# Expert gate and up product with the weights stationary, staged by GpSimd, instead of moving

## The chip, the cores and the metric

The kernel runs on one core of a Trainium2 chip. The metric is the device time of one execution in microseconds; the kernel before takes 1613.21 us as the median of three runs (1612.98 to 1614.73). TensorE (PE, with its weight loads shown as PEld), VectorE (DVE), ScalarE (ACT), GpSimd (POOL) and SyncE (SP) each work through an instruction stream of their own and meet at semaphores.

## The reference, cut to what matters

A cross attention over 16 batches of 512 rows, and then a mixture of experts on all 8192 rows. The part that is changed is the inner product of each expert. In float32, with D = 256, F = 128 and 16 experts, two of which are chosen for each row:

```python
for each expert e:                       # wg, wu: 256 x 128; wd: 128 x 256
    y = silu(xf @ wg) * (xf @ wu) @ wd
    routed += y * c[:, e]                # c is nonzero for the two chosen experts of a row
out = x + routed + shared                # shared: one more such net for every row
```

The kernel doesn't multiply every row with every expert. Rows are scattered into one list per expert, and the lists are cut into tiles of 128 rows.

## The kernel before, in words

The kernel has three stages. The attention stage fills the first two thirds. In its last part the rows are scattered by GpSimd (indirect DMAs, line 560) into the DRAM buffer expert_in. The expert stage (what this change is about) works on 144 tiles of 128 rows, each of one expert, whose number stands in tile_expert and is known only at run time. The last stage adds the shared net and gathers each row's two results (GpSimd's indirect DMAs, line 643).

The expert stage is a pipeline over a tile counter i, the same on TensorE, VectorE and ScalarE: `ewalk` writes the first 24 steps out, runs five passes of a loop with 24 steps in its body (BODY), and writes the last 6 steps out. In step i, in this order:

- TensorE multiplies tile i-2 with its gate and up weights (line 1192, reached from estep, writing scoreP), turns the input rows of tile i (two transposes, line 1410, writing turnP), multiplies the hidden values of tile i-4 with Wd (line 1192, writing pvP or outP), and turns the hidden values of tile i-3 (line 1423, writing scoreP).
- ScalarE takes the tanh of tile i-2's gate (line 824), copies tile i's turned input out of PSUM (line 828), issues the store of tile i-5's result (line 833) and copies tile i-4's result out of PSUM (line 841).
- VectorE makes tile i-2's hidden values in two instructions (lines 1091 and 1094) and copies tile i-3's turned hidden values out of PSUM (line 1102).
- SyncE loads the rows of the tiles eight ahead (line 463, a loop with 8 steps in its body).
- GpSimd does nothing in this stage: after the last scatter it waits until all results are stored.

In the gate and up product the rows are the stationary operand (128 x 128, xinT) and the weights move past them (256 columns: gate and up side by side). The result lies with rows on the partitions, so the hidden values have to be turned (line 1423 and the copy of line 1102) before they can be the stationary operand of the product with Wd. A float32 product is two passes on TensorE, each a weight load and a matmul, so a product over the two halves of D is four; a transpose is one.

The expert's number is loaded into a register of TensorE with value_load (`know`, line 1384), one or two of them a step: two ahead of the first step of each loop pass, two in that step, one in each other step. The loads stand in the same instruction stream as the matmuls. In the rows of the trace the buffers are named by what they are cut from: qT holds xinT, xnT holds etanh, ehid and ehidT, work and mem hold the two halves of the gate and up weights, memT holds Wd, work holds yout, and mem holds xin.

Of the kernel before, what the change touches and what calls it, by code (L numbers as in the profile page):

```python
# [5 lines left out]
P = 128  # L6
# [43 lines left out]
def xattn_moe_kernel(nc, x, ctx_1024, Wq, bq, Wk, bk, Wv, bv, Wo, bo, Wr, Wg, Wu, Wd, Sg, Su, Sd, out):  # L50
# [52 lines left out]
    with ExitStack() as ctx:  # L103
# [106 lines left out]
        def reuse(of, n):  # L210
# [28 lines left out]
        etanh, ehid, ehidT = (xnT[:, 0, 0:2 * P].rearrange("p (q n) -> p q n", q=2),  # L239
                              xnT[:, 0, 2 * P:4 * P].rearrange("p (q n) -> p q n", q=2),  # L240
                              xnT[:, 1, 0:2 * P].rearrange("p (q n) -> p q n", q=2))
# [6 lines left out]
        ehTP = [scoreP[:, 512 * i:512 * i + 512] for i in range(2, 4)]  # L248
# [62 lines left out]
        s_eturnc = sem("expert_rows_copied")  # L311
        s_gu = sem("gate_up_done")
        s_eact = sem("expert_tanh")
        s_eh = sem("expert_hidden_step")
        s_ehT = sem("expert_hidden_turned")
        s_ehTc = sem("expert_hiddenT_copied")
# [315 lines left out]


# [15 lines left out]
        def _(act):  # L649
# [167 lines left out]
            def estep(i, r):  # L817
                if live(i, 2, MT):
                    q = r % 2
                    act.wait_ge(s_gu, i - 1)  # L820
                    if since(i, 4):

                        act.wait_ge(s_eh, i * 2 - 6)
                    nc.scalar.activation(etanh[:, q, :], guP[q][:, 0:F], ACT.Tanh, scale=0.5).then_inc(s_eact, 1)  # L824
# [51 lines left out]
        def _(dve):  # L876
# [206 lines left out]
            def estep(i, r):  # L1083
                if live(i, 2, MT):
                    q = r % 2
                    g, u = guP[q][:, 0:F], guP[q][:, F:2 * F]
                    dve.wait_ge(s_eact, i - 1)
                    if since(i, 4):

                        dve.wait_ge(s_ehT, i - 3)  # L1090
                    nc.vector.scalar_tensor_tensor(out=ehid[:, q, :], in0=etanh[:, q, :], scalar=1.0, in1=g,  # L1091
                                                   op0=ALU.add, op1=ALU.mult).then_inc(s_eh, 1)
                    dve.wait_ge(s_eh, i * 2 - 3)
                    nc.vector.scalar_tensor_tensor(out=ehid[:, q, :], in0=ehid[:, q, :], scalar=0.5, in1=u,
                                                   op0=ALU.mult, op1=ALU.mult).then_inc(s_eh, 1)
                if live(i, 3, MT):
                    q = (r - 3) % 2
                    dve.wait_ge(s_ehT, i - 2)
                    if since(i, 5):

                        dve.wait_ge(s_ydone, i - 4)
                    nc.vector.tensor_copy(ehidT[:, q, :], ehTP[q][:, 0:P]).then_inc(s_ehTc, 1)

# [76 lines left out]
        def _(pe):  # L1180
# [206 lines left out]
            def estep(i, r):  # L1387
                if r == 0:

                    expert.clear()  # L1390
                    know(i, r, 2)
                    know(i, r, 4)
                if live(i, 2, MT):
                    q = r % 2
                    e_gu = expert[r - 2]
                    pe.wait_ge(s_eturnc, i - 1)
                    if since(i, 4):

                        pe.wait_ge(s_eh, i * 2 - 6)
                    product(guP[q][:, 0:2 * F], [(xinT[:, q, k, :], Wgu_sb[k][:, bass.ds(e_gu, 1), :]) for k in range(DC)]).then_inc(s_gu, 1)  # L1400

                if r < BODY - 1:
                    know(i + 1, r + 1, 2)
                    know(i + 1, r + 1, 4)
# [7 lines left out]
                if live(i, 4, MT):  # L1412
                    q = r % 2
                    pe.wait_ge(s_ehTc, i - 3)
                    if since(i, 6):
                        pe.wait_ge(s_y, i - 5)
                    product(yP[q][:, 0:D], [(ehidT[:, q, :], Wd_sb[:, bass.ds(expert[r - 4], 1), :])]).then_inc(s_ydone, 1)
                if live(i, 3, MT):
                    q = (r - 3) % 2
                    pe.wait_ge(s_eh, i * 2 - 4)  # L1420
                    if since(i, 5):
                        pe.wait_ge(s_ehTc, i - 4)
                    pe.transpose(ehTP[q][:, 0:P], ehid[:, q, :], ident[:]).then_inc(s_ehT, 1)  # L1423
# [76 lines left out]
```

## Time and profile before

| what | us |
|---|---|
| median of three runs | 1613.21 |
| the profiled execution's own time | 1610.84 |
| its span | 1609.1 |
| expert stage, first gate and up product to that of tile 142 | 1154.42 to 1410.63 |

The span is the profiler's; 1.7 us of the execution's time lie around it. The profiled execution is 2.4 us shorter than the median. Over the span TensorE is busy 93%, VectorE 81%, ScalarE 52% and GpSimd 45%. These are averages over three stages with different limits: in the expert stage VectorE is busy under half of the time and GpSimd not at all.

### The profile page before, as it was taken

To read this page: it belongs to the slowest core of one execution; us is meant where nothing else is said; L and a number is where in the kernel's file an instruction comes from. 1 tells how busy PE (TensorE), PEld (TensorE's weight loads), DVE (VectorE), ACT (ScalarE), POOL (GpSimd) and SP (SyncE) were. 2 spreads that over 40 slices of the span, in tenths; PEclk is the share of its full clock that TensorE was granted. 3 is DMA by queue.
4 is the path that set the end of the run, shared out by engine and by line. 5 is a ranking of instruction groups with operands and counts; after the bars stand their busy time and mean duration, and the time that the engine had idled before them with its cause. 6 is when DMAs were issued, how large, how long until landed. Compare 5 with 4: busy or idle time off the path is not lost.

```text
span 1609.1 us, 30329 instructions
## 1 busy us (share of the span) xinstructions
PE 1496.9 (93%) x8549; PEld 1161.0 (72%) x8550; DVE 1299.2 (81%) x2247; ACT 842.4 (52%) x1609; POOL 716.5 (45%) x930
## 2 busy tenths in 40 slices
PE   6799999999999999999999999986499999989997
PEld 4477877878777787777877778776377777756664
DVE  0999999999999999999999999993444444458877
ACT  3456666665656666666656666653155555521111
POOL 3234354655546555565555655545400000047775
PEclk9899999999999999999999999997699999999999
DMA  5001102012020120211202112024554444334444
GB/s 167 1 1 54 55 14 68 28 55 82 14 68 28 54 81 14 68 38 44 81 14 68 54 31 64 19 61 128 160 159 144 145 145 150 124 91 134 145 134 147
DMA packets 111584, 126.02 MB, mean 78 GB/s; under 512 B 10296, under 2 KB 103279, under 8 KB 111471
## 3 DMA queue, kind: packets, MB, share of 16 engines
q1 hardware_dynamic: 77230, 71.08, 14.5%
q0 software_dynamic: 12352, 33.59, 6.8%
q10 hardware_dynamic: 21888, 19.93, 3.7%
q8 instruction: 61, 1.00, 0.3%
q14 instruction: 53, 0.43, 0.1%
HBM read 78.42 MB, written 46.14 MB: 77 GB/s over the span
## 4 chain that ended last, share of the span: by engine, by line
PE 50%; issue 27%; DVE 18%; POOL 2%; ACT 2%; DVEq 1%; DMA 1%; SPq 0%; ACTq 0%; POOLq 0%
PE scoreP L1192 22%; PE pvP L1282 7%; PE outP L1192 5%; DVE work L1004 5%; PE pvP L1192 4%; PE turnP L1192 4%; DVE work L1015 3%; DVE best L1010 3%; DVE work L967 3%; PE turnP L1235 2%; PE turnP L1410 2%; PE turnP L1276 1%; POOL expert_in L560 1%; PE scoreP L1423 1%; PE turnP L1439 1%
## 5 line engine op out<-in xcount | busy, mean ns | idle before, releaser
L1282 PE MATMUL pvP<-probT,mem 128*128 128x128 f32 (+1 forms) x3328 | 427.0, 276 | 0.0
L1282 PEld LDWEIGHTS pvP<-probT,mem 128*128 128x128 f32 (+1 forms) x3328 | 404.9, 193 | 3.8 <-ACT probT L757 0.2
L1192 PE MATMUL scoreP<-memT,qT 128*128 128x512 f32 (+1 forms) x1024 | 356.0, 500 | 1.7 <-ACT work L734 1.7
L1010 DVE MAX8 best<-work 128x8 f32<-128x1601 f32 x192 | 349.8, 1822 | 9.4 <-DVE work L1004 3.0
L569 POOL TENSOR_TENSOR work<-work 128x1024 f32<-128x1024 f32 (+1 forms) x128 | 220.5, 1744 | 218.0 <-ACT work L768 216.4
L1192 PEld LDWEIGHTS scoreP<-memT,qT 128*128 128x128 f32 x1024 | 188.5, 189 | 146.7 <-issue 123.1
L643 POOL DMA_INDIRECT work<-expert_out,gidx x128 | 126.4, 987 | 327.9 <-issue 308.5
L1015 DVE MATCH_REPLACE8 work<-best,work 128x1601 f32<-128x1601 f32 x128 | 231.8, 1811 | 0.4 <-issue 0.4
L757 ACT ACTIVATE probT<-turnP 128x512 f32<-128x512 f32 (+1 forms) x256 | 124.8, 515 | 142.9 <-PE turnP L1276 142.8
L1091 DVE SCALAR_TENSOR_TENSOR xnT<-xnT,scoreP 128x128 f32<-128x128 f32 x144 | 41.4, 288 | 141.9 <-ACT xnT L824 141.9
L993 DVE MAX8 best<-work 128x8 f32<-128x1601 f32 x64 | 115.9, 1811 | 47.8 <-ACT work L734 47.6
L560 POOL DMA_INDIRECT expert_in<-xn,slot_i x128 | 129.4, 1011 | 45.4 <-issue 31.7
L1276 PE MATMUL turnP<-ident,work 128*128 128x128 f32 (+1 forms) x832 | 123.7, 275 | 17.1 <-POOL work L569 17.1
L731 ACT ACTIVATE work<-scoreP,rowc 128x1024 f32<-128x1024 f32 x64 | 71.3, 1115 | 124.7 <-PE scoreP L1192 120.1
L1276 PEld LDWEIGHTS turnP<-ident,work 128*128 128x128 f32 (+1 forms) x832 | 99.7, 142 | 27.7 <-POOL work L569 18.0
L1004 DVE MATCH_REPLACE8 work<-best,work 128x1601 f32<-128x1601 f32 x64 | 115.9, 1811 | 0.0
L967 DVE MATCH_REPLACE8 work<-best,work 128x1601 f32<-128x1601 f32 x64 | 115.9, 1811 | 0.0
L1192 PE MATMUL scoreP<-mem,Sgu_sb 128*128 128x512 f32 x256 | 112.8, 593 | 0.8 <-ACT mem L854 0.8
L768 ACT ACTIVATE work<-work,negmax 128x1601 f32<-128x1601 f32 x64 | 103.7, 1620 | 10.9 <-DVE work L967 10.8
L774 ACT ACTIVATE work<-work,negmax 128x1601 f32<-128x1601 f32 x64 | 104.2, 1627 | 5.0 <-ACT logit L745 1.9
L1192 PE MATMUL scoreP<-work,qT 128*128 x288 | 88.5, 390 | 8.2 <-issue 6.2
L824 ACT ACTIVATE xnT<-scoreP 128x128 f32<-128x128 f32 x144 | 40.0, 278 | 92.4 <-PE scoreP L1192 92.4
(169 smaller groups left out, 2282.6 us busy)
## 6 DMA issues: line engine op xcount, KB each, us to landing
mem<-in_ctx_dram SPq DMA_DIRECT2D x16, 1536.0 KB
mem<-expert_in SPq DMA_DIRECT2D x144, 128.0 KB, 2.0
expert_out<-work ACTq DMA_DIRECT2D x144, 128.0 KB, 1.7
res<-in_x_dram SPq DMA_DIRECT2D x16, 512.0 KB, 7.1
out_dram<-res SPq DMA_DIRECT2D x15, 512.0 KB, 3.2
expert_in<-xn,slot_i POOLq DMA_INDIRECT x128, 2.4
memT<-in_L_ffn_Wd_dram SPq DMA_DIRECT2D x2, 1024.0 KB, 8.2
work<-expert_out,gidx POOLq DMA_INDIRECT x128, 2.8
```

What stands on the lines that cost most here:

```text
L560: nc.gpsimd.indirect_dma_start(out=expert_in[:, :], out_offset=bass.IndirectOffsetOnAxis(ap=slot_i[:, q, n, k:k + 1], axis=0), in_=xn2[:, ...
L569: nc.gpsimd.tensor_tensor(prob[:, a:z], prob[:, a:z], rest[:, j % 2, a:z], ALU.subtract).then_inc(s_masked, 1)
L643: nc.gpsimd.indirect_dma_start(out=gath[:, h * TPB + r, k, :], out_offset=None, in_=expert_out[:, :], in_offset=bass.IndirectOffsetOnAxis( ...
L757: nc.scalar.activation(probT[0:r, g[0]:g[-1] + 1, :], src[0:r, 0:len(g) * P].rearrange("p (c n) -> p c n", n=P), ACT.Copy).then_inc(s_turn ...
L967: nc.vector.match_replace(rest[:, q, :], best[:, q, 8 * ROUNDS - 8:8 * ROUNDS], rest[:, q, :], GONE).then_inc(s_last, 1)
L993: nc.vector.max(best[:, q, 0:8], score[:, q, :]).then_inc(s_topk, 1)
L1004: nc.vector.match_replace(rest[:, q, :], best[:, q, 0:8], score[:, q, :], GONE).then_inc(s_topk, 1)
L1010: nc.vector.max(b8, rest[:, q, :]).then_inc(s_topk, 1)
L1015: nc.vector.match_replace(rest[:, q, :], b8, rest[:, q, :], GONE).then_inc(s_topk, 1)
L1192: mm = pe.matmul(to, lhsT, rhs, start=(n == 0), stop=(n == len(terms) - 1))
L1276: mm = pe.transpose(to[0:rows(c), n * P:(n + 1) * P], prob[:, c * P:c * P + rows(c)], ident[:])
L1282: mm = pe.matmul(pvP[:, h * P:(h + 1) * P], mem[0:rows(c), mq, c, h * P:(h + 1) * P], probT[0:rows(c), c, :], start=(c == 0), stop=(c == S ...
```

## The change

The rows become the moving operand (128 columns) and the weights the stationary one. The stationary operand is no longer taken from a place in the weights that depends on the expert: GpSimd copies the tile's gate and up weights (two copies of 128 x 256) to one of two fixed places (`staged`, in the buffer xn), with a value_load of its own for each tile. It may copy for tile i when the gate and up product of tile i-2 is done, and TensorE's product for tile i waits for the copies. The result has the hidden dimension on the partitions, so that the hidden values are the stationary operand of the product with Wd as they are: the turn of the hidden values, VectorE's copy of them and two semaphores are gone, and the product with Wd comes one step earlier, for tile i-3. TensorE needs the expert's number only for Wd; at the first step of a loop pass it loads one ahead and one in the step.

```diff
+            def stage(i, q):
+                if since(i, 2):
+                    pool.wait_ge(s_gu, i - 1)
+                pool.sem_inc(s_held["pool"], 1)
+                e = pool.value_load(tile_expert[0:1, bass.ds(i, 1)], min_val=0, max_val=E - 1)
+                for k in range(DC):
+                    nc.gpsimd.tensor_copy(staged[:, q, k, :], Wgu_sb[k][:, bass.ds(e, 1), :]).then_inc(s_staged, 1)
+            pool.wait_ge(s_plan, TILES_PLANNED)
+            pool.wait_ge(s_late, LATE_LOADS * 16)
+            pool.wait_ge(s_rowc, B * 2)
+            for i in range(RING):
+                stage(i, i % 2)
+            with pool.Fori(1, MT // RING) as p:
+                for r in range(RING):
+                    stage(p * RING + r, r % 2)
...
# VectorE, estep
                     if since(i, 4):
-                        dve.wait_ge(s_ehT, i - 3)
+                        dve.wait_ge(s_ydone, i - 3)
...
-                if live(i, 3, MT):
-                    q = (r - 3) % 2
-                    dve.wait_ge(s_ehT, i - 2)
-                    if since(i, 5):
-                        dve.wait_ge(s_ydone, i - 4)
-                    nc.vector.tensor_copy(ehidT[:, q, :], ehTP[q][:, 0:P]).then_inc(s_ehTc, 1)
...
# TensorE, estep
-                    know(i, r, 2)
-                    know(i, r, 4)
+                    know(i, r, 3)
...
                     pe.wait_ge(s_eturnc, i - 1)
+                    pe.wait_ge(s_staged, i * 2 - 2)
...
-                    product(guP[q][:, 0:2 * F], [(xinT[:, q, k, :], Wgu_sb[k][:, bass.ds(e_gu, 1), :]) for k in range(DC)]).then_inc(s_gu, 1)
+                    for w in range(2):
+                        mm = product(guP[q][:, w * P:(w + 1) * P],
+                                     [(staged[:, q, k, w * F:(w + 1) * F], xinT[:, q, k, :]) for k in range(DC)])
+                    mm.then_inc(s_gu, 1)
...
-                if live(i, 4, MT):
-                    q = r % 2
-                    pe.wait_ge(s_ehTc, i - 3)
-                    if since(i, 6):
-                        pe.wait_ge(s_y, i - 5)
-                    product(yP[q][:, 0:D], [(ehidT[:, q, :], Wd_sb[:, bass.ds(expert[r - 4], 1), :])]).then_inc(s_ydone, 1)
                 if live(i, 3, MT):
                     q = (r - 3) % 2
                     pe.wait_ge(s_eh, i * 2 - 4)
                     if since(i, 5):
-                        pe.wait_ge(s_ehTc, i - 4)
-                    pe.transpose(ehTP[q][:, 0:P], ehid[:, q, :], ident[:]).then_inc(s_ehT, 1)
+                        pe.wait_ge(s_y, i - 4)
+                    product(yP[q][:, 0:D], [(ehid[:, q, :], Wd_sb[:, bass.ds(expert[r - 3], 1), :])]).then_inc(s_ydone, 1)
```

On TensorE, in the loop of the expert stage, one step read from its product with Wd to the value_load, before (scoreP<-work,qT and scoreP<-mem,qT are the gate and up product, scoreP<-ident,xnT the turn of the hidden values; a row of a product stands for both of its passes; ISA and REGISTER_ALU are register work):

```order
L1192 REGISTER_ALU [waits expert_out_copied,expert_hiddenT_copied]
L1192 MATMUL pvP<-memT,xnT 128x256
L1420 REGISTER_ALU
L1423 MATMUL scoreP<-ident,xnT 128x128 [waits expert_hiddenT_copied,expert_hidden_step]
L1399 ISA [waits expert_rows_copied]
L1192 ISA [waits expert_hidden_step]
L1192 MATMUL scoreP<-work,qT 128x256
L1192 REGISTER_ALU
L1192 MATMUL scoreP<-mem,qT 128x256
L1384 ISA
L1384 TENSOR_LOAD probT
L1384 ISA x2
```

The same stretch of TensorE's loop in the changed kernel (scoreP<-qT,xn is the gate and up product, with the staged weights xn as stationary operand; line 1393 is the value_load):

```order
L1425 REGISTER_ALU
L1201 ISA [waits expert_out_copied,expert_hidden_step]
L1201 MATMUL pvP<-memT,xnT 128x256
L1404 ISA [waits expert_rows_copied]
L1407 REGISTER_ALU [waits expert_gate_up_staged]
L1201 MATMUL scoreP<-qT,xn 128x128 [waits expert_hidden_step]
L1201 MATMUL scoreP<-qT,xn 128x128 x3
L1393 ISA
L1393 TENSOR_LOAD probT
L1393 ISA x2
```

The turn of the hidden values is gone, the wait for the staged weights stands ahead of the gate and up product, and that product is four products of 128 columns where it was two of 256. The two transposes of line 1410 (line 1421 now) follow behind the last row in both.

On GpSimd, behind the last scatters of the attention stage and ahead of its wait for the stored results, nothing stood before. In the loop of the changed kernel one tile is this (xn<-work and xn<-mem are the two copies):

```order
L637 ISA [waits gate_up_done]
L637 TENSOR_LOAD probT
L637 ISA x2
L639 ISA
L639 COPY xn<-work 128x256
L639 REGISTER_ALU
L639 COPY xn<-mem 128x256
```

The wait for the product two tiles back stands ahead of the value_load, so the value_load and both copies lie between that product and the one that needs them.

## Rows read from the trace of the kernel before

**Rows 1.** The page: the span, and the shares of the chain that ended last.
```profile
span 1609.1 us, 30329 instructions
PE 50%; issue 27%; DVE 18%; POOL 2%; ACT 2%; DVEq 1%; DMA 1%; SPq 0%; ACTq 0%; POOLq 0%
```

**Rows 2.** Expert stage by loop pass: us, each engine's busy us (instructions), granted clock, DMA share, GB/s.
```profile
1154.42:1191.98 37.56, 36.53 (x194) 30.41 (x194) 16.89 (x65) 21.38 (x65) 0.00 (x0) 0.96 0.56 166
...
1235.91:1279.18 43.27, 40.98 (x217) 31.96 (x217) 18.71 (x72) 22.71 (x72) 0.00 (x0) 1.00 0.48 146
...
1322.33:1366.85 44.52, 42.18 (x216) 33.43 (x217) 18.80 (x72) 22.75 (x72) 0.00 (x0) 0.96 0.46 142
...
sum 256.21, PE 244.28 PEld 192.84 DVE 110.53 ACT 135.06 POOL 0.00; mean PE 40.71 PEld 32.14 DVE 18.42 ACT 22.51 POOL 0.00
```

**Rows 3.** PE in order of time, a tile of the written-out steps: start, duration, line, tiles.
```profile
1161.39 0.27 PE L1423 MATMUL scoreP<-ident,xnT 128*128 128x128 f32 x1
1161.50 0.60 PE L1192 MATMUL scoreP<-work,qT 128*128 x2
1161.93 0.59 PE L1192 MATMUL scoreP<-mem,qT 128*128 x2
1162.36 0.38 PE L1410 MATMUL turnP<-ident,mem 128*128 128x128 f32 x2
1162.58 0.60 PE L1192 MATMUL pvP<-memT,xnT 128*128 x2
1163.02 0.27 PE L1423 MATMUL scoreP<-ident,xnT 128*128 128x128 f32 x1
```

**Rows 4.** All engines in order of time, a tile inside a loop pass.
```profile
1383.12 0.59 PE L1192 MATMUL scoreP<-mem,qT 128*128 x2
1383.50 0.20 PEld L1410 LDWEIGHTS turnP<-ident,mem 128*128 128x128 f32 x2 [0.19 <-issue]
...
1383.84 0.28 ACT L824 ACTIVATE xnT<-scoreP 128x128 f32<-128x128 f32 x1 [0.52 <-PE scoreP L1192]
...
1384.15 0.29 DVE L1091 SCALAR_TENSOR_TENSOR xnT<-xnT,scoreP 128x128 f32<-128x128 f32 x1 [0.82 <-ACT xnT L824]
...
1384.47 0.29 DVE L1094 SCALAR_TENSOR_TENSOR xnT<-xnT,scoreP 128x128 f32<-128x128 f32 x1
...
1384.59 0.39 ACT L841 ACTIVATE work<-pvP 128x256 f32<-128x256 f32 x1 [0.20 <-PE pvP L1192]
...
1384.80 0.59 PE L1192 MATMUL scoreP<-mem,qT 128*128 x2
```

**Rows 5.** PE in order of time, where a loop pass begins.
```profile
1234.10 0.27 PE L1423 MATMUL scoreP<-ident,xnT 128*128 128x128 f32 x1
1235.91 0.69 PE L1192 MATMUL scoreP<-work,qT 128*128 x2 [1.54 <-issue]
...
1237.78 0.41 PE L1410 MATMUL turnP<-ident,mem 128*128 128x128 f32 x2 [0.74 <-issue]
```

**Rows 6.** PE in order of time: 36 passes of 128 columns, each with its own weight load.
```profile
1107.75 4.18 PE L1282 MATMUL pvP<-probT,mem 128*128 128x128 f32 x36
```

**Rows 7.** POOL's groups, shapes apart: names, count, busy us, mean ns, idle before.
```profile
L599 POOL TENSOR_TENSOR cum<-cum,logit 128x16 f32<-128x16 f32 x64 | 14.2, 222 | 5.9 <-POOL logit L595 1.7
L531 POOL TENSOR_TENSOR xn<-xn 128x256 f32<-128x256 f32 x16 | 11.7, 732 | 1.3
L623 POOL COPY cum<-cum 128x16 f32<-128x16 f32 x16 | 3.1, 196 | 0.0
L501 POOL TENSOR_SCALAR_AFFINE_SELECT ident<-ident 128x128 f32<-128x128 f32 x1 | 0.3, 305 | 0.0
```

**Rows 8.** POOL in order of time: its last scatter.
```profile
1146.38 2.02 POOL L560 DMA_INDIRECT expert_in<-xn,slot_i  x1 [0.30 <-issue]
```

**Rows 9.** DVE in order of time, the end of the expert stage.
```profile
1414.63 0.29 DVE L1094 SCALAR_TENSOR_TENSOR xnT<-xnT,scoreP 128x128 f32<-128x128 f32 x1
...
1416.07 0.29 DVE L1102 COPY xnT<-scoreP 128x128 f32<-128x128 f32 x1 [0.95 <-PE scoreP L1423]
```

More of the change, by code:

```diff
@@ L238, in xattn_moe_kernel @@
         xinT = qT[:].rearrange("p c t -> p (c t)")[:, 0:2 * D].rearrange("p (q c n) -> p q c n", q=2, c=DC)
-        etanh, ehid, ehidT = (xnT[:, 0, 0:2 * P].rearrange("p (q n) -> p q n", q=2),
-                              xnT[:, 0, 2 * P:4 * P].rearrange("p (q n) -> p q n", q=2),
-                              xnT[:, 1, 0:2 * P].rearrange("p (q n) -> p q n", q=2))
+        etanh, ehid = (xnT[:, 0, 0:2 * P].rearrange("p (q n) -> p q n", q=2),
+                       xnT[:, 0, 2 * P:4 * P].rearrange("p (q n) -> p q n", q=2))
+        staged = xn[:].rearrange("p (q c) f -> p q (c f)", q=2).rearrange("p q (c f) -> p q c f", c=DC)
         flat_probT = probT[:].rearrange("p c n -> p (c n)")
@@ L247, in xattn_moe_kernel @@
         guP = [scoreP[:, 512 * i:512 * i + 512] for i in range(2)]
-        ehTP = [scoreP[:, 512 * i:512 * i + 512] for i in range(2, 4)]
         yP = [pvP, outP]
@@ L311, in xattn_moe_kernel @@
         s_eturnc = sem("expert_rows_copied")
+        s_staged = sem("expert_gate_up_staged")
         s_gu = sem("gate_up_done")
@@ L823, in estep @@
                         act.wait_ge(s_eh, i * 2 - 6)
-                    nc.scalar.activation(etanh[:, q, :], guP[q][:, 0:F], ACT.Tanh, scale=0.5).then_inc(s_eact, 1)
+                    nc.scalar.activation(etanh[:, q, :], guP[q][:, 0:P], ACT.Tanh, scale=0.5).then_inc(s_eact, 1)
                 if live(i, 0, MT):
@@ L1085, in estep @@
                     q = r % 2
[L1086 removed]
+                    g, u = guP[q][:, 0:P], guP[q][:, P:2 * P]
                     dve.wait_ge(s_eact, i - 1)
                     if since(i, 4):
[L1090 removed]
+                        dve.wait_ge(s_ydone, i - 3)
                     nc.vector.scalar_tensor_tensor(out=ehid[:, q, :], in0=etanh[:, q, :], scalar=1.0, in1=g,
@@ L1390, in estep @@
                     expert.clear()
-                    know(i, r, 2)
-                    know(i, r, 4)
+                    know(i, r, 3)
                 if live(i, 2, MT):
                     q = r % 2
-                    e_gu = expert[r - 2]
                     pe.wait_ge(s_eturnc, i - 1)
+                    pe.wait_ge(s_staged, i * 2 - 2)
                     if since(i, 4):
                         pe.wait_ge(s_eh, i * 2 - 6)
-                    product(guP[q][:, 0:2 * F], [(xinT[:, q, k, :], Wgu_sb[k][:, bass.ds(e_gu, 1), :]) for k in range(DC)]).then_inc(s_gu, 1)
+                    for w in range(2):
+                        mm = product(guP[q][:, w * P:(w + 1) * P],
+                                     [(staged[:, q, k, w * F:(w + 1) * F], xinT[:, q, k, :]) for k in range(DC)])
+                    mm.then_inc(s_gu, 1)
                 if r < BODY - 1:
-                    know(i + 1, r + 1, 2)
-                    know(i + 1, r + 1, 4)
+                    know(i + 1, r + 1, 3)
                 if live(i, 0, MT):
```

2 lines of the change are left out of this document (removed).

## The prediction

> **What bounds the kernel now.** I read the page's chain first, then the expert stage pass by pass, then single tiles. The reader is to see in the chain [rows 1] that half of the end-setting time is TensorE's own work and 27% is "issue", time in which an engine waits for nothing but its own instruction stream. The stage that the change touches runs from 1154.42 to 1410.63, 256.2 us for 142 tiles or 1.80 us a tile, and TensorE is busy for 244.3 of them [rows 2]. VectorE is busy 110.5 and ScalarE 135.1, so a VectorE instruction less is worth nothing by its length. GpSimd is idle throughout.
>
> A single tile of the written-out steps shows TensorE's work without a gap [rows 3]: gate and up start at 1161.50 and 1161.93, the transposes at 1162.36, the product with Wd at 1162.58, the turn of the hidden values at 1163.02, and one turn starts 1.63 us after the other. By start to start that is 0.86 for gate and up, 0.22 for two transposes, 0.44 for Wd and 0.11 for the turn. One pass of 256 columns takes 0.215, one of 128 takes 0.11.
>
> Inside the loop the same work takes more. A pass of 24 tiles takes 43.27 us [rows 2]. Where it begins TensorE stands still twice, 1.54 us before the first product and 0.74 before the transposes [rows 5]; without these 2.28 a tile takes 40.99/24 = 1.71. The tile of [rows 4] has 1.68 (1383.12 to 1384.80), and its transposes' weight load waited 0.19 for "issue": here the stream of register work and the value_load, not the array, sets the pace. VectorE's second instruction ends at 1384.76, well before it is needed, so the hidden values are no bound.
>
> **The change part by part.** TensorE's array: the turn goes, 0.11 a tile. Gate and up become eight passes of 128 columns with eight weight loads, where there were four of each. Such a stream is in the attention stage: 36 passes in 4.18 us, with 0.27 for the last [rows 6], so (4.18 - 0.27)/35 = 0.112 each. Eight are 0.89, against 0.86. The array's floor is 0.89 + 0.22 + 0.44 = 1.55. The Trainium skill has a rule that speaks against this edit ("TensorE: Matmul & The Clock Gate", section "Back-to-back issue gap"): with a load for each matmul the spacing is set by both, about 81 ns at 128 columns where the columns alone give 56. An estimate by that page is 25 ns for each of four added pairs, 0.1 us a tile or 14 us in all off the gain. The row decides against it: 2 x 0.112 - 0.215 = 0.01 for each pair.
>
> TensorE's instruction stream: one value_load costs half of 1237.78 - 1235.91, since two lie between gate and up and the transposes there [rows 5]: 0.94 at most. Of the 1.68 us of a loop tile that leaves 0.74 for the other 5 register rows and 9 pairs of load and matmul. The change leaves 4 register rows and makes 12 pairs. If pairs are free in the stream, the tile needs 0.94 + 4 x 0.148 = 1.53; if all 14 cost alike (0.053), 0.94 + 16 x 0.053 = 1.79. I take the low end, about the array's 1.55, since 36 pairs in a row never hold up an array that needs 0.112 for each [rows 6]; the high end is a rival.
>
> GpSimd: the copies have no row of their size. A one-input COPY of 16 columns takes 196 ns and a one-input AFFINE_SELECT of 128 columns 305, so 0.97 ns a column and 0.43 us for 256; a two-input TENSOR_TENSOR of 256 columns takes 732 [rows 7], the upper end. Below, half of the slope would give 0.31. I take 0.43, the nearest kind. A page of the Trainium skill ("GPSIMD Engine Reference", section 3.1) puts two-input work at 2.6 cycles an element and a body of few operations at the port's 1.03; by it the copy would be an estimated 0.40, which leaves the sum as it is.
>
> The new wait: GpSimd may start tile i when product i-2 is done, and product i waits for it. The ring for two tiles is: the product 0.89; 0.16 until its end is reported (group end 1162.52 against the next start 1162.36 [rows 3]); 0.13 until the waiting engine starts (1383.71 to 1383.84 [rows 4]); the value_load at TensorE's price, 0.94; two copies 0.86; 0.13 back. That is 3.11, 1.56 a tile. It is level with the array's 1.55, with no slack, and queued behind this wait on TensorE stand the value_load, the transposes and the product with Wd, for which ScalarE and VectorE wait. So I take 1.58. The bounds of the ring: with 0.31 a copy 1.44; with 0.73 a copy 1.86.
>
> The product with Wd, one step earlier, waits for the hidden values of tile i-3 and for ScalarE's copy of tile i-5's result. Its turn on the array comes 0.22 + 0.44 + 0.89 + 0.22 = 1.77 us after the array is done with tile i-3's gate and up (two transposes, Wd, the next gate and up, two transposes). In [rows 4] that is done at 1383.12 + 0.43 = 1383.55; the hidden values end at 1384.76, 1.21 later, and the copy of line 841 ends at 1384.98, 1.43 later. With 0.13 to start they fit by 0.43 and 0.21. If that cover is gone, each 0.1 costs 0.1 a tile.
>
> Where a pass begins, one value_load less stands before the first product (1.54 - 0.94 = 0.60 is left) and one less behind it (0.74 goes but for 0.05). That saves 1.63. GpSimd's own loop begins anew every eight tiles. No row shows what that costs it: between nothing and, by the gap that is left for TensorE, 0.60, which on 17 occasions would be 10 us. A tile leaves GpSimd's stream 1.55 - 0.94 = 0.61 free, so I take nothing. The first tiles cost nothing: GpSimd is free at 1148.40 [rows 8] and the first product starts at 1154.42, against 0.94 + 0.86 for staging. VectorE's last copy goes: its last hidden values end at 1414.92, the last copy at 1416.36 [rows 9], and the next stage starts behind it, 1.4 earlier.
>
> The sum:
> - 5 passes of 24 tiles, 1.71 to 1.58: 0.128 x 120 = 15.4
> - 5 starts of a pass: 5 x 1.63 = 8.1
> - 22 written-out tiles, 1.63 to 1.58: 1.1
> - the end of the stage: 1.4
>
> Together 26.0 off the profiled execution's own 1610.8 (span 1609.1 and 1.7 around it), 1584.8. The median of the runs lies 2.4 above that execution, so the forecast is 1587. The last stage moves as a whole and keeps its length.
>
> **The rivals.**
> - *The instruction stream stays the bound.* For it: rows 4 show it is the bound now, and three pairs are added. Against it: rows 6. At 1.79 a tile the passes lose 0.082 x 120 = 9.8 and the written-out tiles 3.5, the pass starts and the end give 9.5: 1613.2 + 3.8 = 1617; at the middle, 1.66, it is 1599.
> - *GpSimd takes its tiles one after the other, and is the bound (slower).* If its value_load doesn't run beside the copies of the tile before, a tile takes 0.94 + 0.86 + 0.13 = 1.93. From 1.80 (256.2/142) on this decides for slower, and it hides the pass starts. 142 x 1.93 = 274.1, 17.9 more, less 1.4 at the end: 1630. For it: no row shows GpSimd with a value_load. Against it: TensorE's own load runs beside its array [rows 4].
> - *The copies cost as the two-input rows.* The ring is 3.71, 1.86 a tile, 142 x 1.86 = 264.1, 7.9 more, less 1.4: 1620. For it: they read and write 256 columns like that row; against it: one operand, and the two one-input rows agree on a low slope.
>
> **How the numbers follow.** The forecast has 0.70, its own range 1580 to 1597: at 1.55 a tile and with the half-clock stretches of two passes gone (44.52 - 43.27 = 1.25 each) it saves about 33, at 1.65 about 16. The issue rival has 0.14 (0.09 of it near the middle, 0.05 at its end), the serial GpSimd 0.07, the dear copies 0.05, anything else 0.04. A measurement of this kernel can tell 0.2%, 3.2 us, from no change. Faster by more: 0.70 + 0.09 + 0.03 = 0.82; within: 0.05; slower: 0.13. The range for 8 in 10 reaches past the middle of the issue rival: 1578 to 1609.
>
> **What would show it.** In the changed trace: passes of 39 us where there were 43; TensorE's pitch 1.55 to 1.60 in a plain tile, with the eight passes 0.112 apart; at a pass start one gap of about 0.6 and next to none behind it; GpSimd's copies 0.40 to 0.45 each. The forecast is wrong if TensorE's product waits for GpSimd's copy tile after tile (a rival by GpSimd, to be told apart by the copy's length and by whether it ran back to back), or if the transposes' load still waits for issue at a pitch over 1.65.

## The result and the profile after

The changed kernel takes 1584.85 us (median of 4 runs, 1583.62 to 1586.59) where the kernel before took 1613.97 beside it (1612.98 to 1615.8). The ratio is 0.9816, with a 95% interval of 0.9803 to 0.983: 29 us faster, and 2 us under the forecast of 1587. A second set of runs of the same kernel, told of below as e11, gives 1583.65. The profiled execution took 1583.62 us.

I look first where the prediction looked, at the page's chain [rows 1] and at the expert stage pass by pass [rows 2]. The page of the changed kernel, its span and the shares of the chain that ended last:

```profile
span 1581.9 us, 31982 instructions
PE 49%; issue 26%; DVE 16%; POOL 3%; ACT 2%; POOLq 1%; DVEq 1%; DMA 1%; SPq 0%; ACTq 0%
```

The shares hardly move. A change of 27 us in a span of 1609 isn't to be read there, but in the stage. The changed kernel's expert stage by loop pass, cut where each pass starts its first product (window, its us, busy us and instructions of PE, PEld, DVE, ACT, POOL, granted clock, DMA share, GB/s):

```profile
1156.36:1192.21 35.85, 35.50 (x263) 33.92 (x263) 12.65 (x44) 21.16 (x65) 15.64 (x43) 0.95 0.55 164
1192.21:1231.24 39.03, 38.14 (x289) 35.90 (x289) 13.79 (x48) 22.52 (x73) 18.31 (x50) 1.00 0.56 170
1231.24:1269.77 38.53, 37.64 (x288) 35.88 (x289) 13.81 (x48) 22.43 (x72) 17.91 (x49) 1.00 0.53 165
...
sum 228.72, PE 224.69 PEld 213.37 DVE 81.60 ACT 133.49 POOL 104.81; mean PE 37.45 PEld 35.56 DVE 13.60 ACT 22.25 POOL 17.47
```

From the first product to the last the stage takes 228.7 us where it took 256.2: 27.5 less. A pass takes 38.5 where it took 43.3, TensorE makes 12 matmuls a tile instead of 9 (289/24 against 217/24) in less time, and GpSimd is busy 105 us where it was idle. None of the five loop passes shows a granted clock under 1.00 (the first stretch, 0.95, is the written-out steps). Before, two passes did, each with a stretch at the lower of the two levels: that of 44.52 us in [rows 2], and the last:

```profile
1366.85:1410.63 43.78, 42.06 (x217) 33.30 (x217) 18.72 (x72) 22.75 (x72) 0.00 (x0) 0.96 0.39 122
```

A tile inside a loop pass of the changed kernel, all engines in order of time (start, duration, engine, line, operation, idle before and what ended it), the answer to [rows 4]:

```profile
1298.19 1.05 PE L1201 MATMUL scoreP<-qT,xn 128*128 128x128 f32 x8
1298.46 0.29 DVE L1111 SCALAR_TENSOR_TENSOR xnT<-xnT,scoreP 128x128 f32<-128x128 f32 x1
...
1298.58 0.40 POOL L639 COPY xn<-work 128x256 f32 x1 [0.85 <-PE scoreP L1201]
1298.92 0.40 POOL L639 COPY xn<-mem 128x256 f32 x1
1298.97 0.25 PEld L1421 LDWEIGHTS turnP<-ident,mem 128*128 128x128 f32 x2
1299.08 0.38 PE L1421 MATMUL turnP<-ident,mem 128*128 128x128 f32 x2
...
1299.30 0.60 PE L1201 MATMUL outP<-memT,xnT 128*128 x2
1299.37 0.28 ACT L841 ACTIVATE xnT<-scoreP 128x128 f32<-128x128 f32 x1 [0.44 <-PE scoreP L1201]
...
1299.74 1.05 PE L1201 MATMUL scoreP<-qT,xn 128*128 128x128 f32 x8
...
1300.13 0.40 POOL L639 COPY xn<-work 128x256 f32 x1 [0.80 <-issue]
```

By start to start, gate and up take 0.89 (1298.19 to 1299.08), two transposes 0.22, Wd 0.44, and the tile 1.55. The time from one tile's start to the next one's is its pitch; over the plain tiles of the stage it is 1.54. The transposes' load has no wait for "issue", which it had in [rows 4]; GpSimd's two copies take 0.40 each, start 0.34 apart, and end at 1299.32, 0.42 before the product that reads them.

Where a pass begins, the answer to [rows 5], TensorE alone:

```profile
1308.40 1.15 PE L1201 MATMUL scoreP<-qT,xn 128*128 128x128 f32 x8 [0.78 <-POOL xn L639]
1309.54 0.41 PE L1421 MATMUL turnP<-ident,mem 128*128 128x128 f32 x2
```

One gap of 0.78 is left in front. Behind the product the transposes start 1.14 after it instead of 0.89, so 0.25 stands idle there. The row names GpSimd's copy as what ended the gap. Experiment e1 shows that this name misleads. The trace has TensorE's instruction stream at work all through it: the loop's branch starts at 1307.06, the value_load takes from 1307.46 to 1308.06, three register and wait rows follow, and the first weight load starts at 1308.39, with no wait between them.

The waits of the stage, of both kernels (engine, line, what it waited for, us in total, times, longest). Before, from 1191.98 to 1410.63:

```profile
PEld turnP L1410 <- issue: 23.9, 100, 1.1
```

After, from 1190 to 1380:

```profile
PEld scoreP L1201 <- DVE xnT L1111: 5.6, 5, 1.3
PE scoreP L1201 <- POOL xn L639: 3.3, 4, 0.9
...
PEld turnP L1421 <- issue: 0.2, 1, 0.2
```

The wait for the instruction stream that stood in front of the transposes in 100 tiles is gone, and TensorE's wait for GpSimd is seen at four pass starts, not tile after tile. The wait that names VectorE is the same gap, as the pass's first weight load shows it (1.18 us before 1308.39).

The end of the stage, the answer to [rows 9], with the first product of the last stage:

```profile
1388.32 0.29 DVE L1111 SCALAR_TENSOR_TENSOR xnT<-xnT,scoreP 128x128 f32<-128x128 f32 x1
...
1388.67 1.37 DVE L1123 TENSOR_SCALAR xn<-res,norm 128x256 f32<-128x256 f32 x4
...
1392.30 3.70 PE L1201 MATMUL scoreP<-mem,Sgu_sb 128*128 128x512 f32 x8 [0.80 <-ACT mem L871]
```

VectorE turns to the next stage 0.06 behind its last hidden value. Before, a copy that came 1.4 later stood between.

### The profile page after: what moved, and what is told of

It reads as the page before. It is cut to its first block, busy times and chain, and to the rows that moved or that the text cites. A ratio compares the mean times of both kernels' runs of the same rounds, so it can differ in the third digit from the quotient of the medians.

```text
span 1581.9 us, 31982 instructions
## 1 busy us (share of the span) xinstructions
PE 1478.5 (93%) x8981; PEld 1183.9 (75%) x8982; DVE 1269.9 (80%) x2103; ACT 840.2 (53%) x1609; POOL 822.0 (52%) x1219
## 4 chain that ended last, share of the span: by engine, by line
PE 49%; issue 26%; DVE 16%; POOL 3%; ACT 2%; POOLq 1%; DVEq 1%; DMA 1%; SPq 0%; ACTq 0%
PE scoreP L1201 21%; PE pvP L1291 9%; PE outP L1201 5%; DVE work L1021 5%; PE turnP L1201 5%; PE pvP L1201 3%; DVE work L1032 3%; PE turnP L1244 3%; DVE best L1027 2%; DVE work L984 2%; PE turnP L1421 2%; PE turnP L1285 2%; POOLq L637 1%; POOL xn L639 1%; POOL expert_in L558 1%
## 5 line engine op out<-in xcount | busy, mean ns | idle before, releaser
L1201 PEld LDWEIGHTS scoreP<-qT,xn 128*128 128x128 f32 x1152 | 152.3, 194 | 13.4 <-DVE xnT L1111 5.6
L1201 PE MATMUL scoreP<-qT,xn 128*128 128x128 f32 x1152 | 154.1, 277 | 3.9 <-POOL xn L639 3.3
L639 POOL COPY xn<-work 128x256 f32 x144 | 57.7, 400 | 128.5 <-issue 75.9
L785 ACT ACTIVATE work<-work,negmax 128x1601 f32<-128x1601 f32 x64 | 103.7, 1620 | 10.7 <-DVE work L984 10.7
```

Of the source, the lines that this page charges most:

```text
L1201: mm = pe.matmul(to, lhsT, rhs, start=(n == 0), stop=(n == len(terms) - 1))
```

## The experiments

What was open: the forecast had the array (1.55), the ring over the two staged places (1.56) and TensorE's instruction stream (1.53 to 1.79) almost level, so the measured 1.54 could be due to any of them. (The ring is the circle of waits over two tiles: GpSimd waits for a product, loads the expert's number and copies, and the product two tiles on waits for the copies.) Theory A is that the array sets the pace now, and that before it was the instruction stream inside the loop. The rivals are that the ring sets it, or that the stream still does; and for the gain, that it is the turn of the hidden values that was saved, or the value_load, or the pass starts. "Stage" below is the time from the first tile's tanh to the last tile's tanh on ScalarE: 257.6 us before, 229.4 after. Every ratio is to the kernel before in the same comparison, with its 95% interval.

**e1: no staging at all.** The gate and up weights of expert 0 are read in place for every tile (so the products of all other experts are left out), and GpSimd copies nothing.

```diff
-            def stage(i, q): ... (and its calls)
...
-                    pe.wait_ge(s_staged, i * 2 - 2)
...
-                                     [(staged[:, q, k, w * F:(w + 1) * F], xinT[:, q, k, :]) for k in range(DC)])
+                                     [(Wgu_sb[k][:, 0, w * F:(w + 1) * F], xinT[:, q, k, :]) for k in range(DC)])
```

> The changed kernel with the stationary gate and up weights taken from expert 0's fixed place, nothing staged by GpSimd and no wait for it (gate and up of all tiles use expert 0's weights). Theory A, the array sets the pace of a plain tile and the ring through GpSimd is hidden: pitch 1.54 us as in the changed kernel, whole time within 4 us of it (1581 to 1586 beside a before of 1614; the 3.3 us in which products waited for a copy, nearly all at pass starts, may go). Theory B, the ring through GpSimd sets 1.54: the pitch falls, by 0.05 or more a tile, and the time by 7 us or more, below 1578.

Measured: 1583.15 us (1579.71 to 1585.19), ratio 0.9801, interval 0.9779 to 0.9822. That is level with the changed kernel. Stage 227.0, 2.4 less than with staging. TensorE where a pass begins, and the next tile:

```profile
1305.30 0.48 PE L1181 MATMUL scoreP<-qT,work 128*128 128x128 f32 x2 [0.63 <-DVE xnT L1091]
...
1307.14 0.38 PE L1181 MATMUL scoreP<-qT,work 128*128 128x128 f32 x2
...
1308.68 0.38 PE L1181 MATMUL scoreP<-qT,work 128*128 128x128 f32 x2
```

The plain tile is 1308.68 - 1307.14 = 1.54, the same with nothing staged: neither the wait nor the copies cost anything in it. And the gap at the pass start is here as well, 0.63, now with VectorE's hidden value as its name. A gap that stays when the work it is put down to is taken away is not that work. What both kernels have at that place is the loop's branch and the value_load.

**e2: only the staging, on the kernel before.** GpSimd stages as in the change, the weights remain the moving operand, and the turn stays. Of the two value_loads ahead of a pass's first product one goes, and of the two behind it one; the register rows for the weights' address go too, and the wait for the copies comes.

```diff
+            def stage(i, q): ... (and its calls, as in the change)
...
-                    know(i, r, 2)
                     know(i, r, 4)
...
-                    e_gu = expert[r - 2]
+                    pe.wait_ge(s_staged, i * 2 - 2)
...
-                    product(guP[q][:, 0:2 * F], [(xinT[:, q, k, :], Wgu_sb[k][:, bass.ds(e_gu, 1), :]) for k in range(DC)]).then_inc(s_gu, 1)
+                    product(guP[q][:, 0:2 * F], [(xinT[:, q, k, :], staged[:, q, k, :]) for k in range(DC)]).then_inc(s_gu, 1)
...
-                    know(i + 1, r + 1, 2)
                     know(i + 1, r + 1, 4)
```

> The kernel before with one part of the change: GpSimd stages the tile's weights, but they still move (256 columns), the rows stay stationary, the turn of the hidden values and its copy stay. Theory A, the instruction stream was the bound in the loop and fixed addresses relieve it: pitch from 1.68 to the array's 1.63, a pass start of some 1.0 us instead of 2.3, so a pass of about 40 us and a whole time of 1596 to 1600; the rest up to the changed kernel (11 to 14 us) is the turn's array time and the end of the stage. Theory B, the gain comes from the turn and the shorter chain alone: this kernel stays at 1612 or above.

Measured: 1600.9 us (1598.69 to 1602.05), ratio 0.9902, interval 0.9882 to 0.9922. Stage 245.6. The written-out tiles keep 1.63, and loop tiles keep 1.68. TensorE, a written-out tile:

```profile
1162.83 0.59 PE L1214 MATMUL scoreP<-xn,qT 128*128 128x256 f32 x2
...
1163.26 0.38 PE L1430 MATMUL turnP<-ident,mem 128*128 128x128 f32 x2
...
1164.88 0.38 PE L1430 MATMUL turnP<-ident,mem 128*128 128x128 f32 x2
```

and loop tiles, all engines, where the copies wait for the product and not the product for them:

```profile
1301.64 1.06 PE L1214 MATMUL scoreP<-xn,qT 128*128 128x256 f32 x4
...
1301.89 0.40 POOL L643 COPY xn<-work 128x256 f32 x1 [0.96 <-PE scoreP L1214]
...
1303.32 1.06 PE L1214 MATMUL scoreP<-xn,qT 128*128 128x256 f32 x4
```

I had expected 1.63 in the loop too, the array's pace, and that is a miss. The staged wait took the place in the stream of the register rows that went (from one value_load to the next TensorE's stream has 12 rows of register work, waits and value_load in a plain loop tile of either kernel), so the loop tile stayed 0.05 above what the array needs (1303.32 - 1301.64 = 1.68, against 1164.88 - 1163.26 = 1.62). The 12 us of gain come from the pass starts and what follows them: a pass takes 41.65 where it took 43.2.

**e3: the change, with the value_loads as before.** The expert's number is loaded for lags 2 and 4 again instead of 3, so that two loads stand ahead of a pass's first product and two behind it, instead of one and one.

```diff
-                    know(i, r, 3)
+                    know(i, r, 2)
+                    know(i, r, 4)
...
-                    know(i + 1, r + 1, 3)
+                    know(i + 1, r + 1, 2)
+                    know(i + 1, r + 1, 4)
```

> The changed kernel with the expert numbers loaded as before: two ahead of the first product of a pass and two behind it, one in each other step (the additional numbers aren't used). Theory A, each load that stands with an empty array ahead of it costs its whole 0.9: a pass start longer by 1.8 us, 9 us in all, 1593 to 1596, plain tiles unchanged at 1.54. Theory B, the pass start is bounded by something else (GpSimd's copy, the restart of the loop): under 3 us more.

Measured: 1593.49 us (1592.26 to 1597.88), ratio 0.9869, interval 0.9847 to 0.9892. Stage 240.2, 10.8 more than after. TensorE at a pass start:

```profile
1271.03 1.15 PE L1201 MATMUL scoreP<-qT,xn 128*128 128x128 f32 x8 [1.61 <-POOL xn L639]
1272.79 0.66 PE L1423 MATMUL turnP<-ident,mem 128*128 128x128 f32 x2 [0.61 <-issue]
...
1274.12 1.91 PE L1201 MATMUL scoreP<-qT,xn 128*128 128x128 f32 x8
```

The gaps are 1.61 and 0.61, near those of the kernel before (1.54 and 0.74 in [rows 5]), and here too the first carries GpSimd's name though GpSimd's work is unchanged. Plain tiles stay at 1.54. By the tanh rows the five passes take 40.59, 40.12, 41.35, 40.01 and 40.82, so an undisturbed pass start costs 40.12 - 38.53 = 1.6 more for two more value_loads, 0.8 each. Behind the gap two of the passes have a stretch at half the clock, some 1.2 us each: the last row's eight passes take 1.91 where they else take 1.05, at a granted clock of 0.53 from 1274.1 to 1276.0. 5 x 1.6 + 2 x 1.2 = 10.4 of the 10.8.

**e4: one more copy by GpSimd in each tile.** It goes to a place that nobody reads.

```diff
+                for _ in range(1):
+                    nc.gpsimd.tensor_copy(spare[:, q, _, :], Wgu_sb[1][:, bass.ds(e, 1), :])
                 for k in range(DC):
```

> The changed kernel with one more GpSimd copy of 128 x 256 per tile (to a place that nobody reads), ahead of the two that count; it adds 0.34 us to GpSimd's tile. Theory A, GpSimd counts only through the ring over two tiles: that ring is 2.81 us by the changed trace (product's start 1313.46 to the copy's end 1316.14 and 0.13 to wake), 3.15 with the copy, so the pitch goes from 1.54 to 1.57 or 1.58 and the time by 4 to 7 us, to about 1590. Theory B, GpSimd works its tiles one after the other (wait, value_load, copies: 1.58 us) and is already level with the pitch: the whole 0.34 shows, pitch 1.88, 48 us more, 1633.

Measured: 1594.32 us (1593.19 to 1595.78), ratio 0.9863, interval 0.9845 to 0.9882. Stage 240.0. Loop tiles, all engines:

```profile
1301.28 1.05 PE L1204 MATMUL scoreP<-qT,xn 128*128 128x128 f32 x8
...
1301.59 0.40 POOL L640 COPY xn2T<-mem 128x256 f32 x1 [0.58 <-issue]
1301.93 0.40 POOL L642 COPY xn<-work 128x256 f32 x1
...
1302.27 0.40 POOL L642 COPY xn<-mem 128x256 f32 x1
...
1302.80 0.97 PEld L1204 LDWEIGHTS scoreP<-qT,xn 128*128 128x128 f32 x8 [0.17 <-issue]
1302.87 1.10 PE L1204 MATMUL scoreP<-qT,xn 128*128 128x128 f32 x8
```

Now the ring is the bound: the last copy ends at 1302.67 and the product starts 0.20 later. The pitch is 1.636 in the median. I had expected 1.57 to 1.58; so the ring is longer than I took it for, by some 0.12 over two tiles. Measured, it is 2 x 1.636 = 3.27 with three copies, and one copy more stretches GpSimd's stream by 0.34 (1301.93 - 1301.59), so 2.93 in the changed kernel: 1.465 a tile, 0.08 under the array's 1.54. An addition of 0.34 of work in a helper cost the tile only 0.10.

**e5: two more copies.** As e4, with `range(2)`.

> The changed kernel with two more GpSimd copies per tile ahead of the two that count, 0.68 us. Theory A, the ring over two tiles is what GpSimd's time counts through, and it is 2.93 us in the changed kernel (the run with one more copy had 2 x 1.636 = 3.27 less 0.34): 3.61, pitch 1.80, stage some 37 us longer than the changed kernel's less what the pass starts hide, 1618 to 1624. Theory B, GpSimd's own tile (wait, value_load, copies one after the other, 1.58 + 0.68) is the bound: pitch 2.2 or more, 1670 or above.

Measured: 1613.06 us (1611.09 to 1617.74), ratio 0.999, interval 0.9977 to 1.0004. Stage 259.4. TensorE, loop tiles:

```profile
1291.09 1.15 PE L1204 MATMUL scoreP<-qT,xn 128*128 128x128 f32 x8
...
1292.82 1.10 PE L1204 MATMUL scoreP<-qT,xn 128*128 128x128 f32 x8
...
1294.68 1.15 PE L1204 MATMUL scoreP<-qT,xn 128*128 128x128 f32 x8
```

(1294.68 - 1291.09)/2 = 1.80, as expected: 2.93 + 2 x 0.34 = 3.61 for two tiles. The whole kernel came out 5 us under the low end of what I had expected. At this pace a pass start is mostly hidden: by the tanh rows a pass takes 43.63, that is 0.4 beyond 24 x 1.80, where the changed kernel's 38.53 is 1.6 beyond 24 x 1.54. With 0.68 more on GpSimd for each tile the change would be worth nothing: that is the price at which the rival of the dear copies decides.

**e9: more rows in TensorE's stream.** Three waits that are long satisfied are added to each tile. They came out as two rows more, since two waits share one.

```diff
+                    if since(i, 8):
+                        pe.wait_ge(s_eact, i - 5)
+                        pe.wait_ge(s_ydone, i - 6)
+                        pe.wait_ge(s_gu, i - 4)
```

> The changed kernel with three more semaphore waits on TensorE in each tile, ahead of the gate and up product, each satisfied several tiles earlier; they only lengthen TensorE's instruction stream. Theory A (what bounded the kernel before inside a pass is the stream of register and wait rows with the value_load; the change went under it by dropping the turn's rows): the stream of the changed kernel needs some 1.43 us a tile, three rows of some 0.10 take it past the array's 1.54, pitch 1.70 to 1.80 inside a pass, 1.54 in the written-out tiles if those have spare, whole time 20 to 30 us more than the changed kernel (1607 to 1617 beside a before of 1614). Theory B (the stream has no part in the pace, the array and the ring alone set it): pitch stays 1.54, under 3 us more.

Measured: 1596.33 us (1592.75 to 1601.86), ratio 0.9895, interval 0.9875 to 0.9915. Stage 242.8. TensorE, a loop tile and a written-out one:

```profile
1300.53 1.05 PE L1201 MATMUL scoreP<-qT,xn 128*128 128x128 f32 x8
...
1302.19 1.05 PE L1201 MATMUL scoreP<-qT,xn 128*128 128x128 f32 x8
```

```profile
1161.63 1.05 PE L1201 MATMUL scoreP<-qT,xn 128*128 128x128 f32 x8
...
1163.17 1.05 PE L1201 MATMUL scoreP<-qT,xn 128*128 128x128 f32 x8
```

1.66 in the loop, 1.54 in the steps that are written out, with the same waits in both. So it is not the waits as such that cost, but their rows on top of the register work and the value_load, which stand in the loop alone. I had expected 1.70 to 1.80 and overrated the rows. Two rows made at least 1.66 - 1.54 = 0.12 of difference, so the stream of the changed kernel was under the array by an amount that two rows used up.

How far under can be read from the rows between one value_load and the next. A plain loop tile has 10 in the changed kernel and 12 in e9, and 12 in the kernel before too. Every eighth tile has one row more. By the medians from load to load it takes 1.76 where the plain one takes 1.66 in e9, and 1.78 where the plain one takes 1.68 before: 0.10 for a row. In the changed kernel that tile takes 1.58 where the plain one takes 1.54, as there most of the row disappears under the array. By the 0.10 the stream of the changed kernel needs an estimated 1.66 - 0.20 = 1.46. The pairs of load and matmul cost the stream nothing that shows: 12 rows are 1.66 with 12 pairs (e9) and 1.68 with 9 (before).

**e6 and e8: a loop body of 48 steps instead of 24**, in the changed kernel (e6) and in the kernel before (e8).

```diff
-    BODY = 3 * RING
+    BODY = 6 * RING
```

> The changed kernel with 48 steps in the loop body of the expert stage instead of 24: two passes and so three starts of a pass fewer. Theory A (a pass start costs 1.4 to 1.6 us, the value_load and the branch with an empty array): 3 x 1.5 = 4 to 5 us less than the changed kernel, ratio to before near 0.979. Theory B (the cost at a pass start is taken back, or more instructions cost as much to fetch): no difference, ratio 0.981 to 0.982.

> The kernel before with 48 steps in the loop body: three pass starts fewer, nothing of the change. Theory A (a start of the pass costs before 2.7 us beyond its pitch, and its plain tiles stay at 1.68 to 1.71 because the instruction stream is still the bound): 3 x 2.7 = 7 to 9 us less than before, ratio 0.994 to 0.996. Theory B (the register arithmetic of the loop is paid per pass, not per tile): more, down to 0.985, since plain tiles get nearer to 1.63.

Measured: e6 1584.33 us (1582.28 to 1587.4), ratio 0.9814, interval 0.9798 to 0.9831: nothing won. e8 1600.47 us (1599.11 to 1604.27), ratio 0.9911, interval 0.9896 to 0.9926, stage 246.55: 14 us won, nearly twice the 7 to 9 that I had expected. The stage has 11.1 of them: what the starts take beyond 1.63 a tile fell from 16.9 to 7.2, more than 3 x 2.7, since two of the five before have a half-clock stretch and take over 4 each; and 24 more tiles run at 1.63 instead of 1.70. The rest doesn't show in the stage of the profiled executions, and outside it nothing was changed. Why e6 won nothing is seen in its trace, TensorE where the second pass begins:

```profile
1304.10 0.60 PE L1201 MATMUL pvP<-memT,xnT 128*128 x2
1308.99 1.46 PE L1201 MATMUL scoreP<-qT,xn 128*128 128x128 f32 x8 [4.29 <-issue]
1310.24 0.63 PE L1421 MATMUL turnP<-ident,mem 128*128 128x128 f32 x2
```

4.29 us of standing still for "issue", and half clock behind it (0.63 where 0.38 stands elsewhere, at a granted clock of 0.50 from 1310.2 to 1312.0). The trace tells where they went: into the loop's branch itself. Its row on TensorE's stream, in e6 and then in the changed kernel (duration in ns least/median/most, start of the first and the last):

```profile
L364 PEldq COMPARE_BRANCH  x2: 83/1932/3780, 1304.1 to 1385.5; - x2
L364 PEldq COMPARE_BRANCH  x5: 76/214/244, 1229.8 to 1384.2; - x5
```

A branch back takes 0.21 to 0.24 us with 24 steps in the body and took 3.78 with 48; the shortest of each is the way out of the loop. On ScalarE the row behind its branch comes 2.84 later in e6 and 2.79 later in e8, against 0.23 to 0.26 with 24 steps, while e8's branch on TensorE took 0.24. So the longer body makes the branch dear on some engines and not on others; what the branch waits for no run here shows.

**e7 and e10: all 144 steps written out, no loop**, in the changed kernel (e7) and in the kernel before (e10).

```diff
-    BODY = 3 * RING
+    BODY = 18 * RING
...
-            with eng.Fori(1, MT // BODY) as p:
-                for r in range(BODY):
-                    step(p * BODY + r, r)
```

> The changed kernel with all 144 steps of the expert stage written out for TensorE, ScalarE and VectorE, no loop: no pass start, and waits on constants. Theory A: 6 x 1.5 = 7 to 9 us less than the changed kernel, pitch 1.54 throughout, ratio to before 0.976 to 0.978. Theory B: as for the longer body, no difference, or the longer program costs at the start of the kernel.

> The kernel before with all 144 steps of the expert stage written out, no loop, nothing of the change. Theory A (in the loop the instruction stream and the pass starts are the bound; without a loop the array is, at 1.63 a tile): pitch 1.63 throughout, expert stage some 234 us where it was 258, whole time 1589 to 1593, and the changed kernel written out the same way (1573) is then 0.085 x 142 + 1.4 = 13.5 us faster, which is what the turn alone costs the array and the end. Theory B (the change owes its gain to the turn wherever it stands, the loop costs little): under 12 us less than before.

Measured: e7 1573.13 us (1571.15 to 1577.86), ratio 0.9747, interval 0.973 to 0.9763, stage 221.1. e10 1587.08 us (1586.81 to 1591.97), ratio 0.9824, interval 0.9803 to 0.9845, stage 233.4. TensorE in e7, and then in e10:

```profile
1300.32 1.05 PE L1198 MATMUL scoreP<-qT,xn 128*128 128x128 f32 x8
...
1301.86 1.05 PE L1198 MATMUL scoreP<-qT,xn 128*128 128x128 f32 x8
```

```profile
1299.92 0.60 PE L1189 MATMUL scoreP<-work,qT 128*128 x2
...
1301.55 0.60 PE L1189 MATMUL scoreP<-work,qT 128*128 x2
```

Without the loop the two differ by what the array does: 1.54 against 1.63. From the first tanh to the first turn of the last stage it is 223.8 against 237.3, 13.5 apart, and (1.63 - 1.545) x 142 + 1.4 for VectorE's copy is 13.5. Written out, the kernel before is as fast as the changed kernel with its loop, to within a few us. Both edits together, e7, beat both kernels: some 11 us under the changed one, where theory A had expected a ratio of 0.976 to 0.978. In the stage it is 229.4 - 221.1 = 8.3, within the 7 to 9 of theory A: 6.6 for the five starts, 0.4 for the end of the loop, and most of the rest in the tiles of 1.58 to 1.61 that each pass of the changed kernel has. Two of these three are the tiles with one row more (e9); the third stands in e1 too, and no run tells its cause. GpSimd's and SyncE's own loops are not it, since they run in e7 as before. The profiled executions are 12.5 apart, and 3.8 of that lies ahead of the stage, where the work is the same.

**e11: the changed kernel again**, unchanged.

> The changed kernel again, as it is, beside the others on one chip: 0.9816 of before within the interval it had (0.9803 to 0.983), that is 1584 to 1589.

Measured: 1583.65 us (1583.24 to 1586.67), ratio 0.9799, interval 0.978 to 0.9818. The result repeats, and the intervals of both comparisons overlap.

One variant wasn't tried: stationary weights read in place at the tile's own expert, with no staging. So its own time stays open; e1 bounds what it could bring: 2.4 us of stage.

## Why the prediction was right

The main step came out as forecast: the array took the place of the instruction stream as the bound. The ring, taken to be level with the array, had slack, and that the total was met within 2 us is in part luck, as some of the misses below cancel. From the first tanh to the first turn of the next stage the stage shrank from 261.6 to 232.1 us, 29.5 where the sum had 26.0. Point by point:

- **What bounds the kernel before.** The instruction stream inside the loop, as the prediction read it from [rows 4]. Shown from both sides: without the loop the same tile takes 1.63 and not 1.68 (e10), and staging alone leaves 1.68 (e2), since it swaps rows for rows. Of the gain, 12.1 us are the array's and 1.4 the end of the stage (e7 against e10); e2 against the change gives 249.6 - 232.1 = 17.5 for taking out the turn inside the loop, as that shortens the stream too.
- **The array's floor.** 1.55 was forecast, 1.54 measured. That this is what sets the pace is shown by e1, which has no ring, and by e7 and the written-out tiles, where no stream of the loop stands in the way: all have 1.54. Eight loads and passes of 128 columns take 0.89, as forecast from [rows 6]. By the rule of the Trainium skill that the prediction weighed ("TensorE: Matmul & The Clock Gate", section "Back-to-back issue gap") it would be an estimated 1.65 a tile. This trace, in float32, doesn't show that cost.
- **The instruction stream after the change.** The low end, 1.53, was taken; the stream is under 1.54, and e9 shows that two rows more bring it back as the bound. The middle and the high end of that rival are out. The terms inside the 1.53 were off all the same: beside the value_load's own four rows a plain tile's stream has 8 rows before and 6 after, where the prediction had 5 and 4, and a row costs 0.10 and not 0.148. That makes an estimated 1.46 (e9).
- **The ring: the term that was mis-sized.** 3.11 was worked out for two tiles, 2.93 measured (e4), so 1.465 a tile and not 1.56, and it has slack where the prediction saw none. Three of its terms were off. The value_load was taken at TensorE's price of 0.94; the array's end to the first copy's start is 1300.13 - 1299.08 = 1.05 in all, where 0.16 + 0.13 + 0.94 = 1.23 stood. The copies overlap: 0.74 for both, not 0.86. And the way back is 0.20 (e4), not 0.13. With these the ring is 0.89 + 1.05 + 0.74 + 0.20 = 2.88, near the 2.93. The length of one copy, 0.43, was near to the measured 0.40. The Trainium skill's figure in "GPSIMD Engine Reference", section 3.1, from which the prediction had worked out an estimate of 0.40, agrees with that row.
- **Passes.** The prediction had 15.4 for plain tiles and 8.1 for the starts, 23.5; by the tanh rows the five passes shrank from 218.56 to 192.76, 25.8. Counted the prediction's way a loop tile of the changed kernel takes (38.53 - 0.78 - 0.25)/24 = 1.56, since a few are not plain: 0.146 x 120 = 17.5. The starts saved 2.28 - 1.03 = 1.25 each, 6.2, and not 8.1: 0.78 and 0.25 are left where 0.60 and 0.05 were forecast. The rest, 2.5, is what the range had but the forecast didn't: two passes lost their half-clock stretches (1.25 each by [rows 2]). 17.5 + 6.2 + 2.5 = 26.2. So two misses of opposite sign, the pitch (2.1 more) and the starts (1.9 less), nearly cancel, and that is luck.
- **Written-out tiles and the end.** 1.7 against 1.1 forecast (the first 22 tiles from 36.86 to 35.18), and 1.95 against 1.4.
- **GpSimd one tile after the other**, the rival that ended slower: out. Its copies come every 1.55. The idle time in front of them, 0.80 in the changed kernel, shrinks to 0.58 with a third copy (e4) and to 0.25 with a fourth (e5), so the value_load runs beside the copies of the tile before.
- **Dear copies**: out by the 0.40, and e5 puts the price at which they would have decided, 0.68 more a tile.
- **Around the stage.** In the profiled executions the changed kernel's stage starts 1.94 later and its last stage takes 0.3 longer. 29.5 - 1.9 - 0.3 = 27.2 is the difference of the spans. Nothing in the change touches the work before the stage, and over the traces of all the kernels here the first tanh lies between 1154.50 and 1161.74, so this is no cost of the change. The sum's 26.0 is 1.2 short of these 27.2, and the median lies 1.2 above the profiled execution where 2.4 had been added; the two make up the 2 us between forecast and result.

## What to carry to other kernels

Where a loop's steps also stand written out ahead of it, compare one engine's pitch in both: if the loop's is longer with the same matmuls, its instruction stream is the bound, and an edit is worth what it takes out of the stream. A removed row that is replaced by a wait is worth nothing, the two value_loads at a pass start are worth 1.6 us, and writing the loop out was worth here about as much as the change itself.

A helper engine that stages a tile ahead in two places is to be sized by its ring over two tiles, with the delay after the product and its own loads in it. Here it then cost nothing up to its slack, and half of each further microsecond (0.34 more cost 0.10 a tile, 0.68 cost 0.26).

A wait's name in the profile is a suspicion: take the named work away and see if the gap stays.

## What the runs showed of the hardware

- A GpSimd copy of 128x256 has a duration of 0.40 us but lets the next one start after 0.34.
- Satisfied waits are merged: three more waits a tile came out as two more rows, and in steps with constant values they cost nothing (1.54, e9), while in the loop they cost 0.12.
- A row of register work or waiting costs 0.10 us of TensorE's stream where the stream is the bound (1.68 to 1.78 before, 1.66 to 1.76 in e9), and pairs of load and matmul cost it nothing that shows (9 pairs 1.68, 12 pairs 1.66, each with 12 rows).
- A longer loop body can make the branch back dearer: 3.78 us on TensorE with 48 steps in e6, 0.21 to 0.24 with 24, and 0.24 with 48 in e8. So the length alone doesn't explain it.
- After a gap of 1.6 us TensorE was seen at the half clock in two of five passes (e3), after 0.8 in none of the changed kernel's.
